# A state-space decoder layer on eight cores: the ramp's order of work, and unit matrix products in TensorE's waits

### What does this kernel compute?

```python
proj = hidden_states @ in_proj_w.T
gate, xBC, dt = proj[..., :D_IN], proj[..., D_IN:D_IN + CONV_DIM], proj[..., D_IN + CONV_DIM:]
xBC = silu(conv_b + sum(conv_w[:, i] * xp[:, i:i + l, :] for i in range(K)))
dt = softplus(dt + dt_bias); A = -exp(A_log)
y = _ssd(x * dt[..., None], dt * A, Bm, Cm) + D * x
hg = y * silu(gate)
y = hg * rsqrt(mean(hg * hg) + EPS) * norm_w @ out_proj_w.T
...
def _smooth_quant_linear(x, w):
    s = sqrt(max|x| over tokens / max|w| over rows)
    xs, ws = x / s, w * s
    x_q, w_q = round(xs / x_scale), round(ws / w_scale)     # scales: row maxima / 127
    return x_q @ w_q.T * x_scale * w_scale.T
...
x = x + mixer(layernorm(x))
x = x + down(silu(gate_part) * up_part)                     # both linears quantized
x = x + experts(layernorm(x))                               # 8 experts, weights from a router
```

### What was edited?

On the ramp, up to the loop's second step:

- TensorE's `dt` projection of a tile of tokens waits for that tile's low part only, not for all four.
- VectorE does `win_split(1)` after the `dt` work instead of ahead of it, and `win_split(2)` ahead of `conv(2)`; `proj(2)` stands behind the products of the cumulative decays; `conv_in(2)` stands behind `conv_out(0)`.
- `win_split(3)` and `win_split(4)` move on both engines from step -1 to step 0.
- The mask product of block 0 goes ahead of its first state, and both exponentials of block 0 ahead of `conv_in(3)`.
- GpSimd zeroes the third unit behind `difference(0)`.

Behind the scan, `keep_clock(n)` gives TensorE n products of the unit matrix by itself, 128 x 128 by 128 x 512 in bf16, into a PSUM bank that nothing reads: 42 of them in seven places. To leave that bank free, the banks of the scales, turns and quantized products are dealt anew, and an activation's turned tile waits for the clamp before it.

```diff
--- before.py
+++ after.py
@@ -247,9 +247,9 @@
             return (4, 6, 7, 1)[tt]
 
 
-        SM_BANK, SR_BANK, WSC_BANK = (0, 1, 2, 5), (3, 4, 6, 6), 7
-        TURN_BANK = {"w": (0, 1, 2, 5), "x": (3, 4, 0, 1)}
-        QM_BANK = (6, 7, 2, 5)
+        SM_BANK, SR_BANK, WSC_BANK, IDLE_BANK = (0, 1, 2, 2), (3, 4, 6, 6), 7, 5
+        TURN_BANK = {"w": (0, 1, 2, 3), "x": (4, 0, 1, 2)}
+        QM_BANK = (6, 7, 3, 4)
 
         sgl = cac
         hf = gs[:].rearrange("p b t -> p (b t)")[:, 0:2 * L].rearrange("p (b t) -> p b t", b=2)
@@ -538,15 +538,15 @@
             select(tie[:], ALU.is_gt, 0.0, [[1, E], [-1, E]], 0)
             assert done[0] == CONSTS, done[0]
 
-            for g in range(3):
+            def cleared(g):
                 pool.wait_ge(win_low[g], 1)
-                if g == 1:
-                    pool.wait_ge(dar, 1)
                 nc.gpsimd.memset(units[g], 0.0).then_inc(s_zero, 1)
-                if g == 0:
-                    nc.gpsimd.memset(worka[:, 0:1536], 0.0).then_inc(s_zero, 1)
-                if g == 1:
-                    nc.gpsimd.memset(ssum, 0.0).then_inc(sqa, 1)
+
+            cleared(0)
+            nc.gpsimd.memset(worka[:, 0:1536], 0.0).then_inc(s_zero, 1)
+            pool.wait_ge(dar, 1)
+            cleared(1)
+            nc.gpsimd.memset(ssum, 0.0).then_inc(sqa, 1)
 
             def by_head(v):
                 return v.rearrange("p (h d) -> p h d", d=HD)
@@ -583,6 +583,7 @@
             pool.wait_ge(ecd, 2)
             nc.gpsimd.tensor_tensor(e128, e128, dt[:], ALU.mult).then_inc(e128d, 1)
             difference(0)
+            cleared(2)
             for i in TURN:
                 n, c, y = i + 1, i + 2, i - 1
                 if 0 <= n < NX:
@@ -695,7 +696,6 @@
                                  ACT.Copy).then_inc(c32d, 1)
             conv_in(1)
             win_split(2)
-            conv_in(2)
             act.wait_ge(cum, 2)
             nc.scalar.activation(rows_of(e128), ps[:, 3, 0:TT * HEADS], ACT.Exp)
             nc.scalar.activation(rows_of(e64[:]), ps[:, 3, TT * HEADS:], ACT.Exp).then_inc(ecd, 1)
@@ -705,8 +705,10 @@
             act.wait_ge(cum, 4)
             nc.scalar.activation(heads_e[:, 0:L], ps[0:HEADS, 6, :], ACT.Exp)
             nc.scalar.activation(heads_e[:, L:], ps[0:HEADS, 7, :], ACT.Exp).then_inc(hed, 1)
-            for m in range(3):
-                conv_out(m)
+            conv_out(0)
+            conv_in(2)
+            conv_out(1)
+            conv_out(2)
             act.wait_ge(bt, 1)
             nc.scalar.activation(btok[:], ps[:, 2, :].rearrange("p (t c) -> p t c", t=TT), ACT.Copy).then_inc(btd, 1)
             act.wait_ge(ld_small, 16 * SMALL)
@@ -720,15 +722,15 @@
                 if 0 <= n < NX:
                     act.wait_ge(subd, n + 1)
                     own.link(nc.scalar.activation(eb[n % 2], eb[n % 2], ACT.Relu, scale=-1.0))
-                    if n == 0:
-                        conv_in(3)
                     nc.scalar.activation(eb[n % 2], eb[n % 2], ACT.Exp, scale=-1.0).then_inc(ed, 1)
                 if i == 6:
                     gate_silu(n)
                 if c < NX:
-                    if n:
-                        conv_in(c + 2)
+                    conv_in(c + 2)
                     conv_out(c + 2)
+                if i == 0:
+                    win_split(3)
+                    win_split(4)
                 if 0 <= y:
                     act.wait_ge(yd, y + 1)
                     nc.scalar.activation(hth[:, y, :], hg[y % 2], ACT.Copy).then_inc(hid, 1)
@@ -738,9 +740,6 @@
                     act.wait_ge(ld_wout[n % 2], 16 * (n // 2 + 1))
                     nc.scalar.activation(wout_h[:, n, :], wst[:, n % 2], ACT.Identity,
                                          scale=nw[:, n:n + 1]).then_inc(wout_high, 1)
-                if n == 0:
-                    win_split(3)
-                    win_split(4)
                 if 0 <= n < NX - 1:
                     gate_silu(n)
                 if i == 6:
@@ -881,8 +880,6 @@
                 t = slice(tt * P, (tt + 1) * P)
                 nc.vector.tensor_tensor(xnl[:, :, t], ps[:, 4 + tt, :].rearrange("p (k t) -> p k t", k=KD), xnh[:, :, t],
                                         ALU.subtract).then_inc(t1l, 1)
-            win_split(1)
-
             def conv(m):
                 cc = (m + NX) if m < 2 else m - 2
                 dve.wait_ge(cin, m + 1)
@@ -910,10 +907,11 @@
                 da[:].rearrange("p t (q h) -> p q t h", h=QH), dt[:],
                 expa_bc[:].rearrange("p (q h) -> p q h", h=QH).unsqueeze(2).to_broadcast([P, NX, TT, QH]),
                 ALU.mult).then_inc(dar, 1)
+            win_split(1)
             conv(0)
             conv(1)
+            win_split(2)
             conv(2)
-            win_split(2)
 
             dve.wait_ge(gp, 1)
             dve.wait_ge(s_const, CONSTS)
@@ -925,6 +923,17 @@
                 o = c * CHUNK + BL
                 nc.vector.tensor_scalar(goff[:, :, c, :], g[:, :, o:o + BL], first[:, c:c + 1], None, ALU.mult)
             nc.vector.tensor_copy(g64, g[0:CHUNK, :, CHUNK:]).then_inc(gmr, 1)
+
+            def mask(n):
+                if n == 0:
+                    dve.wait_ge(gmr, 1)
+                dve.wait_ge(ed, n + 1)
+                for half in range(2):
+                    v = eb[n % 2][:, half * 512:(half + 1) * 512].rearrange("p (x h) -> p x h", h=QH)
+                    nc.vector.tensor_tensor(
+                        v, v, gm32[:, 2 * half:2 * half + 2].rearrange("p x t -> p (x t)").unsqueeze(2
+                                                                      ).to_broadcast([P, 2 * BL, QH]),
+                        ALU.mult).then_inc(prd, 1)
 
             def first_low(m):
                 dve.wait_ge(w_high, m + 1)
@@ -981,10 +990,15 @@
                         dve.wait_ge(sqd, y - 1)
                     nc.vector.scalar_tensor_tensor(out=h, in0=xall[y % 3], scalar=dcol[:, y:y + 1], in1=ps[:, 7, :],
                                                    op0=ALU.mult, op1=ALU.add).then_inc(yrd, 1)
+                if n == 0:
+                    mask(n)
                 if 0 <= n < NX:
                     state(n, 0)
                 if c < NX:
                     conv(c + 2)
+                if i == 0:
+                    win_split(3)
+                    win_split(4)
                 if y >= 0:
                     own.wait(spread_u)
                     dve.wait_ge(yrd, y + 1)
@@ -1003,13 +1017,8 @@
                     nc.vector.tensor_tensor(h, h, gs[:, y % 3], ALU.mult).then_inc(yd, 1)
                 if 0 <= n < NX:
                     state(n, 1)
-                    dve.wait_ge(ed, n + 1)
-                    for half in range(2):
-                        v = eb[n % 2][:, half * 512:(half + 1) * 512].rearrange("p (x h) -> p x h", h=QH)
-                        nc.vector.tensor_tensor(
-                            v, v, gm32[:, 2 * half:2 * half + 2].rearrange("p x t -> p (x t)").unsqueeze(2
-                                                                          ).to_broadcast([P, 2 * BL, QH]),
-                            ALU.mult).then_inc(prd, 1)
+                    if n:
+                        mask(n)
                     state(n, 2)
                 if y >= 0:
                     dve.wait_ge(hid, y + 1)
@@ -1019,9 +1028,6 @@
                     nc.vector.scalar_tensor_tensor(out=wout_l[:, n, :], in0=wst[:, n % 2], scalar=nw[:, n:n + 1],
                                                    in1=wout_h[:, n, :], op0=ALU.mult,
                                                    op1=ALU.subtract).then_inc(wout_low, 1)
-                if i == -1:
-                    win_split(3)
-                    win_split(4)
                 if i == 7:
                     first_low(0)
                     first_low(1)
@@ -1119,9 +1125,9 @@
 
                 dve.wait_ge((ld_wnat, ld_w2nat)[lin], 16)
                 for k in range(n):
-                    dve.wait_ge(sbp, 2 * KD * lin + k + 1)
+                    dve.wait_ge(sbp, 2 * KD * lin + (KD if k >= 2 else k + 1))
                     c = slice(k * P, (k + 1) * P)
-                    ins = nc.vector.tensor_tensor(wn[:, :, c], wn[:, :, c], ps[:, SM_BANK[k], 0:P].unsqueeze(1
+                    ins = nc.vector.tensor_tensor(wn[:, :, c], wn[:, :, c], ps[:, SM_BANK[k], k // 3 * P:(k // 3 + 1) * P].unsqueeze(1
                                                                                   ).to_broadcast([P, TT, P]), ALU.mult)
                 link(ins)
                 link(nc.vector.tensor_reduce(wsc[:], wn[:, :, :], AX.X, ALU.max, apply_absolute_value=True))
@@ -1331,8 +1337,8 @@
                 ins.then_inc(pjg, 1)
 
             pe.wait_ge(win_low[0], 1)
-            pe.wait_ge(t1l, TT)
             for tt in range(TT):
+                pe.wait_ge(t1l, tt + 1)
                 t = slice(tt * P, (tt + 1) * P)
                 for k in range(KD):
```

(23 more changed lines are left out.)

### What does the profiler show before the change?

One profiled execution on the slowest core, in us unless ns is written; L12 is line 12 of the kernel. 1 busy time (PEld: TensorE's weight loads), 2 busy tenths in 40 slices (PEclk: granted clock), 3 DMA queues, 4 the chain that ended last, 5 costly groups with the idle time before them and its releaser, 6 DMA issues.

```text
span 500.9 us, 9417 instructions; the slowest of 8 cores (493.8 to 500.9 us)
## 1 busy us (share of the span) xinstructions
PE 436.8 (87%) x3278; PEld 306.9 (61%) x3278; DVE 336.3 (67%) x512; ACT 243.4 (49%) x325; POOL 87.2 (17%) x100
## 2 busy tenths in 40 slices
PE   0688599999999964744799999999999999999997
PEld 0556376666665524432598685886858868588683
DVE  3774748898887887788277767485684856848232
ACT  1555826565573330925367456363563635636120
POOL 5316325454532101110700000000000000000000
PEclk9997879999999995575699999999999999999999
DMA  6977623635329881101468568478384693843001
GB/s 134 284 179 156 165 71 98 146 98 181 86 70 225 251 271 42 43 2 42 124 214 251 163 216 242 138 244 259 129 235 144 204 300 129 247 131 128 2 0 43
DMA packets 59775, 76.23 MB, mean 152 GB/s; under 512 B 6544, under 2 KB 43920, under 8 KB 59344
## 3 DMA queue, kind: packets, MB, share of 16 engines
q1 hardware_dynamic: 58576, 75.51, 52.3%
q10 hardware_dynamic: 1152, 0.12, 0.2%
HBM read 70.50 MB, written 0.92 MB: 143 GB/s over the span
## 4 chain that ended last, share of the span: by engine, by line
PE 68%; DVE 12%; issue 7%; ACT 6%; DMA 2%; POOL 1%; SPq 1%; DVEq 0%; POOLq 0%; ACTq 0%
PE ps L1297 19%; PE ps L1298 19%; PE ps L1299 18%; PE ps L1450 4%; DMA spread_c<-in_upT 2%; PE ps L1437 1%; PE ps L1434 1%; SPq L484 1%; PE ps L1529 1%; PE ps L1422 1%; DVE win L863 1%; DVE cacc L891 1%; DVE win L931 1%; DVE wsc L1127 1%; PE ps L1487 1%
## 5 line engine op out<-in xcount | busy, mean ns | idle before, releaser
L1297 PE MATMUL ps<-bT,win 128*128 128x256 bf16 x256 | 70.6, 276 | 1.7 <-DVE cT L1225 1.7
L1298 PE MATMUL ps<-cT,win 128*128 128x256 bf16 x256 | 70.7, 276 | 0.0
L1299 PE MATMUL ps<-bT,win 128*128 128x256 bf16 x256 | 70.6, 276 | 0.0
L1297 PE MATMUL ps<-bT,worka 128*128 128x256 bf16 x256 | 69.8, 273 | 0.0
L1298 PE MATMUL ps<-cT,worka 128*128 128x256 bf16 x256 | 69.8, 273 | 0.0
L1299 PE MATMUL ps<-bT,workb 128*128 128x256 bf16 x256 | 69.8, 273 | 0.0
L1277 DVE TENSOR_TENSOR gs<-cacc,ps 128x512 f32<-128x512 f32 x32 | 21.9, 683 | 57.8 <-ACT cacc L824 57.6
L824 ACT ACTIVATE cacc<-ps 128x512 f32<-128x512 f32 x32 | 18.9, 589 | 64.6 <-PE ps L1299 64.6
L816 ACT ACTIVATE xn<-gs 128x512 bf16<-128x512 f32 x32 | 20.2, 632 | 59.3 <-DVE gs L1277 56.7
L1280 DVE TENSOR_TENSOR spread_c<-gs,xn 128x512 bf16<-128x512 f32 x32 | 22.2, 693 | 27.1 <-ACT xn L816 27.1
L1260 DVE TENSOR_TENSOR workb<-room,worka 128x1024 bf16<-128x1024 f32 x32 | 37.4, 1222 | 2.8 <-ACT worka L646 2.8
(11 more groups left out here) (272 smaller groups left out, 974.1 us busy)
## 6 DMA issues: line engine op xcount, KB each, us to landing
room<-in_downT SPq DMA_DIRECT2D x32, 512.0 KB, 4.5
room<-in_gateT SPq DMA_DIRECT2D x30, 512.0 KB, 4.7
room<-in_upT SPq DMA_DIRECT2D x30, 512.0 KB, 5.0
room<-in_winT SPq DMA_DIRECT2D x4, 1024.0 KB, 14.9
spread_c<-cums SPq DMA_DIRECT2D x16, 256.0 KB, 5.8
room<-decays SPq DMA_DIRECT2D x64, 64.0 KB, 3.2
et<-spread SPq DMA_DIRECT2D x8, 448.0 KB
wst<-in_woutT SPq DMA_DIRECT2D x8, 256.0 KB, 6.9
```

Of the source, the lines that this page charges most:

```text
L1297: nc.tensor.matmul(dst, wh, mh, start=first, stop=False)
L1298: nc.tensor.matmul(dst, wh, ml, start=False, stop=False)
L1299: return nc.tensor.matmul(dst, wl, mh, start=False, stop=last)
```

### How fast was the old version?

| what | value |
|---|---|
| time, median of 3 runs | 499.81 us (499.14 to 499.96) |
| the profiled execution, time | 502.49 us |
| its span on the profiled core | 500.9 us |
| TensorE, VectorE, ScalarE, GpSimd busy | 87%, 67%, 49%, 17% |
| granted clock of TensorE, 37.5 to 50 us | 0.73 |
| 62.5 to 75 us | 0.72 |
| 87.5 to 150 us | 1.00 |
| 188 to 212 us | 0.50 |
| 220 to 244 us | 0.50 |
| 275 us to the end: TensorE busy 222.6 of 225 us | 1.00 |

### Did it help?

The edit saved 0.75% of the run time.

The changed kernel takes 497.4 us in the median of 7 runs, the kernel before 499.96 us. In some executions the cores of a die show a lower granted clock and the time is longer, as in two of these seven (521.81 and 551.32 us); the ratio leaves those out and is 0.9925, 95% interval 0.9899 to 0.9952, so about 3.8 us are gone (2.4 to 5.0), where 12 were forecast.

What follows compares the result with a forecast made beforehand. The prediction took chains to bound the kernel in two stretches, the ramp and behind the scan, and TensorE elsewhere. About 9 us on the ramp and 3 us behind the scan made 12 us less: 488 us, range 482 to 494 us.

Steps and rivals of the forecast that it cites:

- 9 us on the ramp: Ramp before the scan: moved splits about 5 us, clock 2 us, reordered work about 3 us less some zeroing; 9 or so.
- Moved into step 0, where VectorE has idle time while TensorE is full, they should free about 5 us: Ramp: two weight splits, 4.50 us on VectorE ahead of step 0's first state product, leave TensorE's path; about 5 us gained.
- 2 us more for the clock: Ramp: without TensorE's wait its clock stays up; four turns took 1.06 us against 0.63; 2 us gained.
- The 5 us wait of step 0: TensorE's 5.00 us wait ahead of step 0's first state product, called the clearest wait on the ramp.
- the work ahead of it: Ramp before that wait: earlier dt projection, mask product, exponentials and decays' products; about 3 us, some lost to GpSimd's zeroing.
- the unit products: Behind the scan: they hold TensorE's clock in part and sometimes delay real work; 3 us gained, of some 7 at full clock.
- The sixteen products meant to fill the 7.00 us wait: Behind the scan: 16 unit products to hold the clock through that wait, taking about 7 us at the lower clock.
- The other side: Unit products never raise the clock and block ready work, moved splits starve TensorE in step 0: about 503 us; slower 0.04.

### Why was the prediction wrong?

The forecast was 12 us less, 488 us: 9 us on the ramp and 3 us behind the scan. Measured were 497.4 us against 499.96, and by the ratio of 0.9925 about 3.8 us less. The direction was right, and the size was three times too large, with the time above the top of the range of 494 us.

**The main cause of the measured outcome.** The reorder of the ramp brings the scan's first full step 9.5 us forward, and 5.2 us of it are given back one step later, because the two moved weight splits stand in step 0 where VectorE has to wait for them. ScalarE's copy for the first of them is listed behind a table load and a SiLU, so VectorE waits 3.91 us and then works 4.49 us; TensorE then waits 2.66 us in step 1 and runs its next products at 1.2 GHz, 1.97 us where full clock takes 1.10. With the splits put back, the scan's extra 5 us vanish (94.4 us from first to last placed decay, 99.8 with the move) and the kernel takes 514.56 us against 512.16 on the same chip. With ScalarE's copies alone put ahead of that SiLU, VectorE's wait is gone, the scan takes 97.1 us, the clock stays full on six of eight cores and the experts start at 237.9 us, against 242.4. The 2.2 us that are left of the give-back are of the size by which GpSimd's work beside the splits lengthened them (6.68 us instead of 4.49); no run tests that.

**The step that failed: "Moved into step 0, where VectorE has idle time while TensorE is full, they should free about 5 us", and 2 us more for the clock.** The 5 us wait of step 0 did go, with the lower clock behind it. But VectorE's idle time in step 0 comes late in that step, in the wait for the next block's turn, as the timeline of VectorE before, core 7, has it:

```profile
75.02 0.69 DVE L957 TENSOR_TENSOR worka<-ps,dt 128x512 f32<-128x512 f32 x1 [6.08 <-PE ps L1394]
```

The splits were not put there: they stand in front of the state, mask and output work which the next step needs. Idle time in a step was counted without asking where in the engine's list it lies, and the high part that each split waits for was taken as ready. In place of the 7 us, the move was worth 1.4 us at the end of the scan and 2.4 us by the medians, too little for the scatter to settle. Spreading the two splits over two steps made it worse, 515.88 us, since the wait was paid twice (3.90 and 4.02 us).

The 2 us for the clock were about the right size but read in the wrong place. The four turns of 1.06 us, taken as what the 5 us wait left, start at 42.30 us, and the wait ends at 61.09 us. What it did leave is behind it: from the first state product of step 0 to its placed decays TensorE took 6.6 us before (61.09 to 67.71 us on core 7), and 4.4 us after at full clock (54.08 to 58.50 us on core 6).

**Held only as far as the loop: the work ahead of it.** Said were about 3 us for the tile-by-tile dt projection and the reorder, less something for GpSimd's zeroing, and the first state product comes 3.7 us earlier; the dt projection starts 2.4 us earlier, and no run divides the rest among the pieces moved. But that gain does not arrive whole. With the splits put back and all else as changed, the first state product is 4.1 us earlier than before the change, the first placed decays 1.3 us and the last 1.9 us, so that of the term 1 to 2 us are left. Not foreseen was that the mask product pulled forward makes VectorE wait 3.50 us (5.30 us with the splits put back) for an exponential whose data made a trip through HBM, and that the fourth convolution starts 1.6 us later for it. Putting it back brought the first placed decays 0.6 to 1.9 us forward, but the kernel gained 5.5 us over the one before where the changed kernel gained 6.8, so what it costs is not settled.

**Mis-sized: the unit products, said 3 us, of some 7 at full clock.** Without them the stretch from the last turns to the experts is 2.1 us longer, and the whole kernel 3.1 us (on the chip whose experts take longer). They do raise the clock, in parts: stretches of 1.00 and 0.50 follow one another. But the two linears got nothing of it: from the last turns ahead of them to the last norm's turns behind them it takes 49.4 to 49.6 us before, after, and without the unit products. VectorE is busy there for 30.6 of 36 us, and shorter TensorE pieces end in longer waits of TensorE. The gain lies between the last norm's turns (1.94 us before, 1.09 after) and the experts' first products, 11.5 us before and 9.9 after. The sixteen products meant to fill the 7.00 us wait ahead of those turns were said to take about 7 us at the lower clock (four times 1.87 us is 7.5); they took 4.53 us, and 2.83 us of waiting were left behind them.

**The other side.** On the way to slower, the unit products were said to hold real work up. No delay from them shows; the splits did starve TensorE, but in step 1 and not in step 0.

**What stays open.** By the stages the experts start 5.9 us earlier, by the repeated runs 3.8 us are gone, 5.0 at most by the interval. One execution of each kernel is profiled, and that of before was 502.49 us, 2.5 us above its median, which is of the size of the difference; no run here shows more.

### What carries over to other kernels?

Work moved into an engine's idle time has to wait for nothing in its new place: what it needs from other engines must be moved with it, which here ended a wait of 3.91 us. Look for that wait before the piece's length, and look where in the engine's list the idle time lies; putting the splits right there is the next thing to try, and was not tried here. A gain at one step of a software pipeline is only a loan until the next step has been read: follow one event per step through the loop, before and after. Raising TensorE's clock paid where TensorE is busy nearly all the time, and not where VectorE set the pace of its pieces.

### What did the runs show of the hardware?

A split on VectorE of 128 x 2048 float32 takes 2.28 us by itself. With ScalarE's copies put ahead of the SiLU, the second split of the pair ran beside GpSimd's subtraction of float32 operands: it took 4.46 to 4.51 us on all eight cores, and on core 2, where it took 4.48, GpSimd's took 3.85 us instead of 2.33. In the changed kernel the first addition of a block's output, 128 x 384, took 2.51 us in step 1 beside that GpSimd operation, which itself took its usual 2.33 us, and 0.55 us at best elsewhere in the same trace. VectorE and GpSimd after, core 6:

```profile
74.72 2.51 DVE L1005 TENSOR_TENSOR workb<-workb,et 128x384 f32<-128x384 f32 x1
```

```profile
74.49 2.33 POOL L578 TENSOR_TENSOR decays<-spread_c,worka 128x1024 f32<-128x1024 f32 x1 [1.50 <-DMA room<-decays]
```

The Trainium skill, "SBUF — State Buffer", section "Who interferes with whom", says that a VectorE instruction with two SBUF inputs contends with a GpSimd instruction that reads SBUF; the trace agrees, with 2.2 us added to the pair of splits. So a VectorE piece moved earlier can land on a GpSimd piece that it missed before.

TensorE's clock fell to 0.50 in step 1 of the changed kernel after TensorE had been busy for 1.41 us of 4. The Trainium skill, "TensorE: Matmul & The Clock Gate", section "What's actually happening", names two states, 1.2 and 2.4 GHz, set by recent activity; the products' 1.97 and 1.10 us agree with two levels.
